# Four packed expert tiles moved ahead of the last two experts' groups

### What does this kernel compute?

```python
logits = x @ gate_w.T
mult, sel = _route(logits)                       # two experts a token
combine = jnp.einsum('tk,tke->te', mult, jax.nn.one_hot(sel, E, dtype=x.dtype))
h1 = jnp.einsum('th,eih->eti', x, w1)
h3 = jnp.einsum('th,eih->eti', x, w3)
act = jax.nn.silu(h1) * h3
y = jnp.einsum('eti,ehi->eth', act, w2)
out = jnp.einsum('eth,te->th', y, combine)
...
x = x + gb * _L0_ffn_ref(h, ...)
```

### What was edited?

The plan is made as one list in which a unit carries its tiles, its columns of the slot tables, and whether it is packed. The four packed tiles become units 14 to 17, the groups of experts 6 and 7 units 18 and 19. The separate loops for packed tiles go away on all four engines. A packed tile's rows are now gathered two units ahead like any other's, its hidden values go to alternating buffers, and TensorE waits with the transposes of the hidden values until ScalarE has copied the next unit's rows, since bank 7 serves both. The weight offset is loaded once for the up and once for the down projection.

```diff
+PACKED_AT = E + 6
...
+    for e in range(E):
+        if len(made) == PACKED_AT:
+            for n in range(EXTRA):
+                add(None, [STATIC + n], KI)
+        add(e, [E + q * E + e for q in range(LATER_TILES)], 1)
...
 @@ GpSimd
                 if u.number >= E - 2 and u.number + 2 < UNITS:
-                    for s in plan[u.number + 2].tiles:
-                        fetch(s)
-                if u.number == UNITS - 1:
-                    for s in range(STATIC, ALWAYS):
-                        fetch(s)
+                    ahead = plan[u.number + 2]
+                    for s, c in zip(ahead.tiles, ahead.columns):
+                        fetch(s, c)
                 if u.number:
                     for s in plan[u.number - 1].tiles:
                         landed(s)
-                for s in u.tiles:
-                    add_back(s)
-            for s in plan[-1].tiles:
-                landed(s)
-            for s in range(STATIC, ALWAYS):
-                if s > STATIC:
-                    landed(s - 1)
-                add_back(s)
+                for s, c in zip(u.tiles, u.columns):
+                    add_back(s, c)
...
 @@ ScalarE
+            def copy_actT(u):
+                act.wait_ge(actT_ps_ready, u.packed + 1)
+                act.wait_ge(y_ready, tiles_before(u))
+                act.activation(actT(u)[:, 0:I], actT_ps[:, :], ACT.Copy).then_inc(actT_ready, 1)
...
 @@ TensorE
             def transpose_rows(u):
                 if u.number >= 1:
                     pe.wait_ge(rowsT_ready, u.number)
+                    packed = every[u.number - 1].packed
+                    if packed and u.expert is not None:
+                        pe.wait_ge(actT_ready, packed)
...
+            def transpose_act(u):
+                pe.wait_ge(act_ready, u.steps[0] + 1)
+                if u is not plan[-1] and u is not more[-1]:
+                    pe.wait_ge(rowsT_ready, u.number + 2)
+                for k in range(KI):
+                    last = pe.transpose(actT_ps[:, k * P:(k + 1) * P], act_[:, k * P:(k + 1) * P], ident)
+                last.then_inc(actT_ps_ready, 1)
+
+            def packed_down(u):
+                off = weight_column(u)
+                s = u.tiles[0]
+                pe.wait_ge(actT_ready, u.packed + 1)
...
+                if u.expert is None:
+                    pe.wait_ge(table_ready, 1)
+                    off = weight_column(u)
+                    packed_up(u, off)
+                    down(plan[u.number - 1])
+                    if u.number + 1 < UNITS:
+                        transpose_rows(plan[u.number + 1])
+                    transpose_act(u)
+                    continue
...
-            pe.wait_ge(table_ready, 1)
-            transpose_extra_rows(STATIC)
             down(plan[-1])
-            extra_tiles(STATIC, ALWAYS)
...
 @@ VectorE
             for u in plan[E:]:
+                if u.expert is None:
+                    dve.wait_ge(actT_ps_ready, u.packed)
+                    act_step(u.steps[0], I, act_, 0)
+                    gate_any(plan[u.number - 1])
+                    continue
...
-            gate_unit(plan[-1])
-            extra(STATIC, ALWAYS)
+            gate_any(plan[-1])
```

More of the change, by code:

```diff
@@ L52, with __init__, add @@
 C_END = C_BEFORE + E * E
+PACKED_AT = E + 6
 class Unit:
-    def __init__(self, number, expert, tiles, blocks, first_step):
-        self.number, self.expert, self.tiles, self.blocks = number, expert, tiles, blocks
+    def __init__(self, number, expert, tiles, columns, blocks, first_step):
+        self.number, self.expert, self.tiles, self.columns, self.blocks = number, expert, tiles, columns, blocks
         self.width = len(tiles) * P
         self.steps = range(first_step, first_step + KI // blocks)
+        self.packed = columns[0] - STATIC if expert is None else None
 def units():
[L65 to L71, removed]
+    made = []
+    def add(expert, columns, blocks):
+        tile = made[-1].tiles[-1] + 1 if made else 0
+        step = made[-1].steps[-1] + 1 if made else 0
+        made.append(Unit(len(made), expert, range(tile, tile + len(columns)), columns, blocks, step))
+    for e in range(E):
+        add(e, [e], KI)
+    for e in range(E):
+        if len(made) == PACKED_AT:
+            for n in range(EXTRA):
+                add(None, [STATIC + n], KI)
+        add(e, [E + q * E + e for q in range(LATER_TILES)], 1)
+    always = len(made)
+    for n in range(EXTRA, EXTRA_MAX):
+        add(None, [STATIC + n], KI)
+    return made[:always], made[always:]
 def build(nc, x_in, bT_in, c_in, dT_in, gw_in, w_in, cond_in, wmod_in, const_in, out):
@@ L185, in build @@
         row_to = sb("row_to", SLOTS, U32)
-        plan = units()
+        plan, more = units()
+        every = plan + more
         ROWS_LOW = 5
@@ L203, in actT @@
         def actT(unit):
-            return (actT_first if unit.number < E else actT_later)[unit.number % 2]
+            return (actT_first if unit.number < E or unit.expert is None else actT_later)[unit.number % 2]
         ident = const[:, C_ID:C_ID + P]
@@ L312, in build, with tiles_before @@
         block = ctx.enter_context(nc.Block())
-        STEPS = plan[-1].steps[-1] + 1
         UNITS = len(plan)
-        ALL = STATIC + EXTRA_MAX
-        ALWAYS = STATIC + EXTRA
         def extra_tiles_used(engine):
             return engine.value_load(extra_used[0:1, 0:1], min_val=0, max_val=EXTRA_MAX)
[L322 to L333, removed]
+        def tiles_before(u):
+            return every[u.number - 2].tiles[-1] + 1 if u.number >= 2 else 0
         @block.sync
@@ L441, in shift_h2, with fetch @@
                 pool.tensor_tensor(h2_tiles(b), h2_tiles(b), row(b, 0), ALU.add).then_inc(h2_ready, 1)
-            def fetch(s):
+            def fetch(s, c):
                 h = s % RING
@@ L447, in fetch @@
                     pool.wait_ge(y_gated_ready, s - RING + 1)
-                c = slot_column(s)
                 source = h2_dram[0:SEQ, :] if s < E else h2_dram
@@ L457, in landed, with add_back @@
                     pool.wait_ge(y_added[s % YRING], 16 * (s // YRING + 1))
-            def add_back(s):
+            def add_back(s, c):
                 pool.wait_ge(y_gated_ready, s + 1)
-                c = slot_column(s)
                 pool.indirect_dma_start(out, bass.IndirectOffsetOnAxis(ap=row_to[:, c:c + 1], axis=0),
@@ L484, in _ @@
             pool.wait_ge(comb_stored[0], 16)
-            fetch(0)
-            fetch(1)
+            fetch(0, 0)
+            fetch(1, 1)
             power2(3)
             scale_h2(2)
-            fetch(2)
+            fetch(2, 2)
             shift_h2(2)
-            fetch(3)
+            fetch(3, 3)
             scale_h2(3)
@@ L495, in _ @@
             for s in range(4, E):
-                fetch(s)
+                fetch(s, s)
             pool.wait_ge(x1_stored, 16 * BATCH)
@@ L525, in _ @@
             with pool.If(used > EXTRA):
[L526 to L533, removed]
+                fetch(more[0].tiles[0], more[0].columns[0])
+                for u in more:
+                    if u is not more[-1]:
+                        fetch(u.tiles[0] + 1, u.columns[0] + 1)
+                    for s in every[u.number - 1].tiles:
+                        landed(s)
+                    add_back(u.tiles[0], u.columns[0])
+                landed(more[-1].tiles[0])
+            for s in plan[-1].tiles:
+                landed(s)
         @block.scalar
@@ L640, in _ @@
                     exponentials(BATCH - 1)
[L643 to L656, removed]
+                if u.expert is None:
+                    copy_actT(u)
             used = extra_tiles_used(act)
             with act.If(used > EXTRA):
-                copy_extra_rowsT(ALWAYS)
-                for s in range(ALWAYS, ALL):
-                    extra(s, s + 1 < ALL)
+                copy_rowsT(more[0])
+                for u in more:
+                    silu_step(u.steps[0], I)
+                    if u is not more[-1]:
+                        copy_rowsT(every[u.number + 1])
+                    copy_actT(u)
         @block.tensor
@@ L843, in up, with static_down @@
                 last.then_inc(done, 1)
-            def down(u):
+            def static_down(u):
                 pe.wait_ge(act_ready, u.steps[-1] + 1)
@@ L874, in later_table, with weight_column, packed_up, down @@
                 last.then_inc(tab_ready, 1)
+            def weight_column(u):
+                return pe.value_load(extra_off[0:1, u.packed:u.packed + 1], min_val=0, max_val=(E - 1) * WSTEP)
+            def packed_up(u, off):
+                st = u.steps[0]
+                for m, ps, done, free in ((0, up1_ps, up1_ready, silu_ready), (W3, up3_ps, up3_ready, act_ready)):
+                    pe.wait_ge(free, st - 1)
+                    for k in range(KD):
+                        last = pe.matmul(ps[st % 2][:, :], rowsT[u.number % 2][:, k * P:(k + 1) * P],
```

(64 more changed lines are left out.)

### What did one profiled run look like?

How to read it: one execution, slowest core, us unless ns; L and a number is a source line. 1 busy time by engine, 2 the same in 40 slices (tenths; PEclk the granted TensorE clock), 3 DMA queues, 4 the chain that set the end, 5 groups by cost and what they waited for, 6 DMA issues and landing times.

```text
span 289.4 us, 3628 instructions
## 1 busy us (share of the span) xinstructions
PE 258.9 (89%) x1298; PEld 191.8 (66%) x1298; DVE 116.1 (40%) x393; ACT 69.8 (24%) x133; POOL 122.3 (42%) x100
## 2 busy tenths in 40 slices
PE   8998899449999995999999999999999999989820
PEld 2476688448999994866767585767667585746510
DVE  2699689667859833122222221222222122211200
ACT  2344655244331110121211212021211201022300
POOL 1113954598404237250726446280826047512240
PEclk9999999558999999799999999999999999999985
DMA  6907999999972216432443516062433116421130
GB/s 235 345 5 266 354 375 400 402 408 395 345 208 23 37 18 136 124 60 69 53 114 36 129 18 127 22 99 66 58 109 36 19 20 139 72 28 18 18 40 5
DMA packets 21741, 39.30 MB, mean 136 GB/s; under 512 B 3780, under 2 KB 16980, under 8 KB 20568
## 3 DMA queue, kind: packets, MB, share of 16 engines
q0 software_dynamic: 8096, 14.32, 25.4%
q1 hardware_dynamic: 13624, 24.71, 24.0%
HBM read 27.94 MB, written 11.09 MB: 135 GB/s over the span
## 4 chain that ended last, share of the span: by engine, by line
PE 57%; POOL 2%; issue 1%; DMA 1%; DVE 1%; POOLq 0%; ACT 0%; DVEq 0%
PE bank L840 31%; PE bank L852 16%; PE bank L923 5%; PE bank L937 2%; PE bank L827 2%; DMA wmod<-h_gb_comb_rows,row_from 1%; POOL out L462 1%; PE bank L930 1%; POOL mod_all L450 0%; DVE xhat_odd L1198 0%; POOL wmod L450 0%; DVE xhat_odd L1191 0%; ACT work L652 0%; DVE x L1191 0%; POOLq L320 0%
## 5 line engine op out<-in xcount | busy, mean ns | idle before, releaser
L840 PE MATMUL bank<-work,experts 128*128 128x128 f32 (+1 forms) x512 | 117.5, 390 | 0.7 <-ACT work L617 0.7
L840 PEld LDWEIGHTS bank<-work,experts 128*128 128x128 f32 x512 | 80.9, 201 | 32.5 <-ACT work L617 1.0
L462 POOL DMA_INDIRECT out<-work,row_to x24 | 37.9, 1580 | 72.7 <-DVE work L1198 58.8
L852 PE MATMUL bank<-experts,x 128*128 128x256 f32 x192 | 42.9, 380 | 0.5 <-DVE x L1191 0.5
L852 PEld LDWEIGHTS bank<-experts,x 128*128 128x128 f32 x192 | 36.4, 190 | 7.1 <-DVE x L1191 0.7
L462 POOL DMA_INDIRECT out<-xhat_odd,row_to x12 | 18.9, 1578 | 40.9 <-DVE xhat_odd L1198 33.6
L1191 DVE TENSOR_TENSOR x<-first_slot_times_token,bank 128x384 f32<-128x384 f32 x16 | 8.9, 554 | 37.7 <-PE bank L840 37.7
L628 ACT ACTIVATE stateT<-bank 128x384 f32<-128x384 f32 (+1 forms) x22 | 11.4, 519 | 50.6 <-PE bank L840 41.8
L450 POOL DMA_INDIRECT wmod<-h_gb_comb_rows,row_from x20 | 19.6, 978 | 8.6 <-issue 5.2
L1191 DVE TENSOR_TENSOR x<-stateT,bank 128x384 f32<-128x384 f32 x16 | 8.9, 554 | 32.7 <-PE bank L840 32.7
L628 ACT ACTIVATE first_slot_times_token<-bank 128x384 f32<-128x384 f32 (+1 forms) x22 | 11.4, 519 | 41.7 <-PE bank L840 38.6
(11 more groups left out here) (165 smaller groups left out, 287.7 us busy)
## 6 DMA issues: line engine op xcount, KB each, us to landing
experts<-w_in SPq DMA_DIRECT2D x8, 1024.0 KB, 10.2
experts<-w_in SPq DMA_DIRECT2D x8, 512.0 KB, 10.7
out<-x SPq DMA_DIRECT2D x4, 512.0 KB, 11.5
h_gb_comb_rows<-mod_all SPq DMA_DIRECT2D x4, 512.0 KB, 9.2
h_gb_comb_rows<-h SPq DMA_DIRECT2D x4, 512.0 KB, 8.6
wmod<-wmod_in SPq DMA_DIRECT2D x2, 768.0 KB, 5.3
mod_all<-mod_rows SPq DMA_DIRECT2D x1, 1536.0 KB, 6.5
x<-x_in SPq DMA_DIRECT2D x2, 512.0 KB, 5.1
```

The lines of the kernel that those rows point to most:

```text
L462: pool.indirect_dma_start(out, bass.IndirectOffsetOnAxis(ap=row_to[:, c:c + 1], axis=0), y_gated[s % YRING], None, compute_op=ALU.add)\
L840: last = pe.matmul(ps[st % 2][:, n * u.width:(n + 1) * u.width], w[:, c0:c0 + P], rowsT[u.number % 2][:, k * u.width:(k + 1) * u.width], s ...
L852: last = pe.matmul(y_ps[s % 2][:, 0:D], actT(u)[:, k * u.width + t * P:k * u.width + (t + 1) * P], w[:, c0:c0 + D], start=(k == 0), stop=( ...
```

### How long did it take before?

| | before |
|---|---|
| median of 3 runs | 293.25 us (291.6 to 294.9) |
| the profiled execution's own time | 291.23 us |
| its span, first to last instruction | 289.4 us |
| PE busy (matmul) | 258.9 us, 89% |
| PE weight load | 191.8 us, 66% |
| DVE / ACT / POOL busy | 116.1 / 69.8 / 122.3 us |
| mean granted TensorE clock | 0.948 |

### What was predicted before the run?

TensorE's matmuls were taken to bound the kernel, so only waits around them could move: minus 2.4 us removed, plus 4.6 to 5 us added, net plus 2 us, giving 295.0 us, range 291.9 to 297.6.

### Did it help?

Slower: a run takes 2.2% more time than it did.

| | before | after |
|---|---|---|
| median | 293.57 us (291.60 to 294.90, 4 runs) | 299.98 us (299.87 to 300.22, 4 runs) |
| ratio after / before | | 1.0225, 95% interval 1.0166 to 1.0285 |
| span of the profiled execution | 289.4 us | 298.3 us |
| PE busy | 258.9 us, 89% | 260.7 us, 87% |

The account below looks back on a forecast made before the run.

Parts of the forecast that it names:

- waits of 0.66 and 0.77 us in the packed tiles go: TensorE's waits in the packed tiles, 0.66 and 0.77 us, forecast to be removed, the 0.77 us one fully exposed.
- issue gap of 0.22 us ahead of a packed up projection: TensorE's wait of 0.22 us in the packed tiles, forecast to be removed.
- shorter end behind the last matmul: From TensorE's end to the last add's end: 3.96 us forecast to become 3.1 us, so 0.8 us goes.
- wait ahead of the last down projection (0.49 us): TensorE's wait before a wide unit's down projection, forecast to stay at the new end, 0.49 us.
- transposes wait for ScalarE's copy: Hidden-value transposes wait for the next rows' copy: 0.5 us for three tiles, 1.1 us before a wide unit, 2.6 us added.
- the matmuls bound the kernel there: From 245 us to its last matmul TensorE idles about two microseconds, so gain is limited to the waits around matmuls.
- The gather term: Unit 18's three gathers go out only behind unit 15's add, landing some 2 us later than TensorE asks for them.
- a little: Loss forecast on unit 19, the last wide group, beside unit 18's late gathers; no separate size given.
- The second load of a packed tile's weight offset: Second loads of the weight offset, included in the added sum of 4.6 to 5 us without their own size.
- The strongest way to the other side: Gathers land in time, ScalarE's slack hides the copies; removed waits and shorter tail give 291.5 us.

### Why was the prediction wrong?

The kernel became slower by 6.4 us (299.98 against 293.57 us), where no change or slightly slower was forecast: 295.0 us, range 291.9 to 297.6. The main cause is that GpSimd, which fetches the rows of a unit of work by indirect DMA, gathers them too late. The rule "gather for unit u+2 behind the add of unit u-1" was harmless while units had three tiles and took 16.2 us each, but a packed tile takes 6.2 us. TensorE then waited 0.69, 0.84, 1.03 and 1.39 us for rows, 3.95 us in all, and a run with the changed kernel's gathers sent one unit earlier, with nothing else altered, had none of these waits and took 294.84 us. So 4.75 us by the trace, about 5 us by the medians, of the 6.4 us are the gathers.

Term by term, from the first matmul of unit 12's down projection to the end of the last add into the output, predicted against traced:

| term | predicted us | traced us |
|---|---|---|
| waits of 0.66 and 0.77 us in the packed tiles go | -1.43 | -1.43 |
| issue gap of 0.22 us ahead of a packed up projection | -0.22 | +0.59 (now 3 x 0.27) |
| shorter end behind the last matmul | -0.8 | -0.84 (3.96 to 3.12) |
| wait ahead of the last down projection (0.49 us) | 0 | +0.21 (now 0.70) |
| transposes wait for ScalarE's copy | +2.6 | +2.74 (0.56, 0.56, 0.57, 1.05) |
| late gathers | +2 to +2.4 | +3.95 |
| overlap lost and slower matmuls beside the waits | 0 | +0.90 (the rest) |
| sum | +2.2 to +2.6 | +6.12 (81.72 to 87.84) |

The prediction rounded its own sum of 2.2 to 2.6 us to 2 us, and its 295.0 us is 1.75 us above the 293.25 us it started from. That rounding is small beside the 3.6 to 4.0 us that the terms missed. Of these, 2.4 to 2.8 us are the gathers with what comes with their waits, 0.8 us the offset's load, and 0.2 us the wait for VectorE.

- That the matmuls bound the kernel there and only the waits around them could move was right: the same 1298 matmul instructions ran.
- The wait for ScalarE's copy and the shorter end were right in mechanism and size. The copy wait could not be had back by dropping it alone, though: TensorE then waited 0.76 to 0.81 us one step later for the same copy and the register load behind it, and that kernel took 301.19 us.
- The gather term was the step that failed. Its mechanism was seen for one unit, the first wide group behind the packed tiles, and there its size was right: about 2 us forecast, 0.84 + 1.03 = 1.87 us traced. But the same queue was not followed to the units on either side. The third packed tile (0.69 us) was left out altogether: its gather went out at 226.99 us behind three adds of a wide group and landed at 231.18 us, while TensorE was ready at 230.6 us. The last wide group, put down as "a little", waited 1.39 us. With what a wait costs beside its idle time the term was 4.75 us and not 2 to 2.4.
- Each wait was priced at its idle time alone. With the gathers early the stretch fell by 0.80 us more than the four waits, 0.2 us for each. Most of this is overlap: without a wait the transposes of rows start 0.16 us before the modelled end of the matmuls ahead of them. The rest is that two transposes next to a gap take 0.41 to 0.44 us in place of 0.38.
- The second load of a packed tile's weight offset was folded into the added terms without a price, and the gap of 0.22 us ahead of a packed up projection counted as gone, where three gaps of 0.27 us came. What mattered was where the first load stood: behind the wait for rows. With the gathers early and no copy wait between packed tiles, moving it ahead of that wait took the kernel from 294.29 to 292.14 us; the second load, dropped in the same edit, had run beside matmuls.
- The wait for VectorE ahead of the last down projection grew from 0.49 to 0.70 us. Before, two transposes of the first packed tile's rows stood ahead of it and filled 0.21 us of the wait, and now nothing does; no run tests that this is the reason.
- The strongest way to the other side, that the gathers land in time, the copies are hidden, and the removed waits and the shorter end give 291.5 us, describes the mended kernel and not the change: gathers earlier, no copy wait between packed tiles, and the offset loaded first gave 292.14 us, 0.7% under before (interval 0.4 to 1.1%).
- The position in itself was not what cost or gained. With all three mends the packed tiles in the middle took 292.14 us and at the end 292.53 us, each within the other's spread. Unmended, with only the tiles put back at the end, the kernel took 295.20 us in place of 299.98 us: the position cost something only together with gathers sent two units ahead.

### What carries over to other kernels?

How far ahead a gather is sent must be counted in time, not in units: when short units are moved between long ones, follow the issuing queue through every unit of the transition, with its issue times and its landing time, since the transfer behind the long unit is as late as the one ahead of it. Put register loads of run-time offsets ahead of the wait that they follow in the data, so that they run while the engine would wait anyway. And price a new wait at more than its idle time, here 0.2 us more for each.

### What did the runs show of the hardware?

A gather of 128 rows took 3.3 to 4.8 us from issue to landing in the trace of the changed kernel, and three in a row go out 1.3 us apart. A weight offset's load on TensorE held up the next matmul by 0.66 us where it stood behind a wait (0.80 us from the end of ScalarE's copy to the matmul, against 0.14 us), and by about nothing where it stood ahead. The load instruction itself took 0.31 to 0.32 us there.

Late in one of these kernels the granted clock fell among waits of at most 1.1 us: with the copy wait dropped but the gathers late, TensorE was busy 2.75 of the 5 us from 245 to 250 us, and from about 249.7 us the clock stood at its lower level (1.2 GHz) for 6.8 us. From 246.49 us to the fall the engine ran only transposes between its waits. In the changed kernel it was busy 2.08 of the same 5 us, ran only transposes from 245.71 to 250.19 us, and kept the full 2.4 GHz. Why one fell and the other not is not settled by these runs.
